# A delta-rule kernel: the chunk inverse begun with a block transposition on VectorE, its products stored compactly, and a new order on every engine

### Which function is being tuned?

```python
q = _l2norm(hidden @ Wq); k = _l2norm(hidden @ Wk); v = hidden @ Wv
q, k, v = (silu(causal_depthwise_conv(z, conv_z)) for z in (q, k, v))     # 4 taps
beta = sigmoid(hidden @ Wb)
g = -exp(A_log) * softplus(hidden @ Wfa @ Wfb + dt_bias)
def step(Sst, inp):                      # once for every token
    qt, kt, vt, gt, bt = inp
    Sst = Sst * exp(gt)[..., :, None]
    err = vt - einsum('bhk,bhkv->bhv', kt, Sst)
    Sst = Sst + bt[..., None, None] * kt[..., :, None] * err[..., None, :]
    return Sst, einsum('bhk,bhkv->bhv', qt, Sst)
gate = hidden @ Wga @ Wgb
out = (rmsnorm(attn) * rms_scale * sigmoid(gate)) @ Wo
```

### What was edited?

- The level 0 result (`start_turned`) is transposed by VectorE as a block transposition into SBUF (`natural0`); `first_natural` on TensorE and its copy on ScalarE are gone.
- Level 1's Y is not copied: VectorE adds the identity to it (`first_sum` into `yfirst`), and one product, `inverse_first`, opens the bank with `start_turned` x (identity + Y). So the identity part and the first level come out of one product.
- Y of levels 2 to 4 is stored compactly: only the half of the columns that is not zero has a place in PSUM and in `ysum`, and ScalarE copies 64 columns instead of 128. Level 5 has its own `ylast`.
- The order of the list of each engine, the slot offset of many operations, the PSUM banks and the semaphores are new. The PE list of a slot begins with level 2 of the inverse of the previous chunk; the inverse of a chunk runs over the boundary of a slot.

```diff
-L_BANK = (4, 7, 7, 2, 3, 2)
-Y_BANK = (None, 3, 7, 2, 3, 2)
-T_BANK, T5_BANK, DG_BANK, KT_BANK, VR_BANK, U_BANK, O_BANK, OT_BANK, WO_BANK, S_BANK, GT_BANK, Q_BANK, K_BANK, NN_BANK, V_BANK, F_BANK = 0, 3, 5, 1, 4, 7, 6, 4, 6, 3, 3, 1, 5, 6, 7, 2
+L_BANK = (7, 6, 7, 4, 1, 2)
+Y_BANK = (None, 3, 3, 5, 7, 6)
+T_BANK, T5_BANK, DG_BANK, KT_BANK, VR_BANK, U_BANK, O_BANK, OT_BANK, WO_BANK, S_BANK, GT_BANK, Q_BANK, K_BANK, NN_BANK, V_BANK, F_BANK = 0, 6, 6, 6, 2, 2, 3, 4, 6, 3, 4, 1, 5, 6, 7, 2
...
-        ysum = sb("ysum", [P, NL - 1, HC])
+        natural0 = sb("natural0", [P, UC])[:, :]
+        ysum = sb("ysum", [P, NL - 3, HC // 2])
+        yfirst = sb("yfirst", [P, HC])[:, :]
+        ylast = sb("ylast", [P, HC])[:, :]
+        id32 = sb("id32", [P, QUARTER])
...
# ScalarE
             def copy_y(l):
-                return eng.activation(ysum[:, l - 1], bank[Y_BANK[l]][:, 0:HC], ACT.Copy)
+                if l == NL - 1:
+                    return eng.activation(ylast, bank[Y_BANK[l]][:, 0:HC], ACT.Copy)
+                return eng.activation(ysum[:, l - 2], bank[Y_BANK[l]][:, 0:HC // 2], ACT.Copy)
...
# TensorE
-            def first_natural():
-                for u in range(G):
-                    for b in range(B):
-                        for j in range(2):
-                            last = eng.matmul(strip(bank[T_BANK][quarter(b, j)], u), block_of(start_turned, b, u, j),
-                                              block_of(id64, b, 0, j), start=(u == 0), stop=False, skip_group_check=True)
-                return last
...
             def inverse_y(p, l):
...
-                            last = eng.matmul(o[quarter(b, j), u, j * per:(j + 1) * per], block_of(pairs[:, l], b, u, j),
-                                              half(strip(natural[quarter(b, j), p], u), h, 0), start=True, stop=True)
+                            right = strip(natural[quarter(b, j), p], u) if l > 1 else block_of(natural0, b, u, j)
+                            last = eng.matmul(o[quarter(b, j), u], block_of(pairs[:, l], b, u, j), half(right, h, 0),
+                                              start=True, stop=True)
...
+            def inverse_first():
+                for u in range(G):
                     for b in range(B):
                         for j in range(2):
+                            last = eng.matmul(strip(bank[T_BANK][quarter(b, j)], u), block_of(start_turned, b, u, j),
+                                              strip(yfirst[quarter(b, j)], u), start=(u == 0), stop=False, skip_group_check=True)
+                return last
...
# VectorE
+            def turn_start():
+                return eng.transpose(natural0, start_turned)
+
+            def first_sum():
+                h = LEVELS[1]
+                own = id32[:, :].rearrange("p (o n t) -> p o n t", o=1, t=2 * h)[:, :, :, 0:h].broadcast_to((P, G, QUARTER // (2 * h), h))
+                return eng.tensor_tensor(yfirst.rearrange("p (u n t) -> p u n t", u=G, t=2 * h)[:, :, :, 0:h], own,
+                                         bank[Y_BANK[1]][:, 0:HC // 2].rearrange("p (u n t) -> p u n t", u=G, t=h), ALU.add)
...
# VectorE's slot, the two new operations
+                if 0 <= nm1 < NCK:
+                    turn_start().then_inc(natural0_ready, 1)
...
+                if 0 <= nm1 < NCK:
+                    after(y1_done, nm1 + 1)
+                    first_sum().then_inc(y1_ready, 1)
```

More of the change, by code:

```diff
@@ L402, in slot @@
[L402 to L412, removed]
+                    if n6 >= 29:
+                        after(kb_ready, n6 - 1)
@@ new lines, in slot @@
+                    eng.dma_start(bb[:, n6 % 2], beta_rows[n6:n6 + 1, :].broadcast_to((P, UN))).then_inc(in_beta[n6 % 2], 16)
+                if 0 <= n7 < NCK:
+                    after(f_done, n7 + 5)
+                    if n7 % NCH < G and n7 // NCH + 1 < NG:
+                        head_weights(n7 // NCH + 1, n7 % NCH)
+                if 0 <= n5 < NCK:
+                    if n5 % NCH == G and 1 <= n5 // NCH < NG - 1:
+                        eng.wait_ge(gate_done, n5 // NCH * NCH)
+                        gate_weights(n5 // NCH + 1)
+                        eng.wait_ge(wo_done, n5 // NCH * NCH)
+                        output_weights(n5 // NCH + 1)
@@ L413, in _ @@
+            for t in range(3, NCK + 7):
                 slot(t)
@@ L544, in slot @@
[L544 to L552, removed]
+                p, q = t % 2, 1 - t % 2
+                i5 = t - 5
+                n9 = t - 9
+                n10 = t - 10
+                n11 = t - 11
@@ new lines, in slot @@
+                if 0 <= n9 < NCK:
+                    after(dec_ready, n9 + 4)
+                    if n9 <= 1:
+                        after(queries_decayed1, n9)
+                    block_totals(q, 0, chunk(dec, n9 % NCH)).then_inc(totals1_ready, 1)
+                    after(totals1_ready, n9 + 1)
+                    block_totals(q, 1).then_inc(totals2_ready, 1)
+                if 0 <= i5 < NCK:
+                    after(q_tap3, i5)
+                    history_in_of(i5).then_inc(history_in, 1)
@@ new lines, in slot @@
+                if 0 <= n11 < NCK:
+                    if n11 == NCK - 2:
+                        early_inverse()
+                    after(osq_ready, n11 + 1)
+                    eng.tensor_tensor(ssq[:, 1], ssq[:, 0], eps_sum[:, :], ALU.add).then_inc(rms_sum, 1)
+                if 0 <= i5 < NCK:
+                    after(q_normed, i5 + 1)
+                    if i5 <= 5:
+                        after(v_copied, i5 + 1)
+                    after(history_in, i5 + 1)
+                    eng.tensor_copy(hist[:, i5 % G], pad[:, :, :, PW:]).then_inc(history_out, 1)
@@ L553, in _ @@
+                if 0 <= n11 < NCK:
+                    after(rms_sum, n11 + 1)
+                    eng.tensor_tensor(ssq[:, 2], ssq[:, 1], mhalf[:, :], ALU.pow).then_inc(rms_ready, 1)
+                if 0 <= n10 < NCK:
+                    after(turned4_ready, n10 + 1)
+                    place_blocks(p).then_inc(blocks_placed, 1)
+            for t in range(5, NCK + 11):
                 slot(t)
@@ L689, in slot @@
                 n3 = t - 3
-                if 0 <= n2 < NCK:
-                    after(kst_done, n2 + 1)
-                    eng.activation(kst, bank[KT_BANK][:, :], ACT.Copy).then_inc(kst_ready, 1)
+                if 0 <= im4 < NCK:
+                    after(z_clipped, im4 + 1)
+                    table(LN_EXP)
+                    eng.activation(zc, zc, ACT.Exp, bias=soft_max[:, :], scale=-1.0).then_inc(z_exp, 1)
                 if 0 <= n3 < NCK:
@@ L768, in slot @@
                     first_tap(0, im4).then_inc(q_tap0, 1)
+                if 0 <= n1 < NCK:
+                    after(y5_done, n1 + 1)
+                    copy_y(5).then_inc(y5_ready, 1)
+                if 0 <= n0 < NCK:
+                    after(natural1_done, n0 + 1)
+                    copy_natural(p).then_inc(natural1_ready, 1)
+                if 0 <= im4 < NCK:
                     if im4 <= 3:
@@ L824, in slot @@
                     eng.activation(gbi(kraw[:, 1]), chunk(qkv[:, 0], nm1 % NCH), ACT.Silu).then_inc(qraw_ready, 1)
+                if 0 <= n1 < NCK:
+                    after(kst_done, n1 + 1)
+                    eng.activation(kst, bank[KT_BANK][:, :], ACT.Copy).then_inc(kst_ready, 1)
+                if 0 <= im5 < NCK:
+                    if im5 == 0:
+                        ln_move(1, 1)
+                        decay_low(0)
+                        eng.wait_ge(chan_ready, 2)
+                    if im5 == 1:
+                        gate_low(0)
+                        decay_low(1)
+                    if im5 == 2:
+                        gate_low(1)
+                        table(LN_EXP)
+                        beta_exponent()
+                    if im5 == 3:
+                        beta_copies()
+                    after(f_done, im5 + 1)
+                    eng.activation(zc, bank[F_BANK][:, :], ACT.Relu, bias=clip[:, head_of(im5):head_of(im5) + 1], scale=-1.0).then_inc(z_clipped, 1)
+                    if im5 <= 3:
+                        after(history_out, im5)
+                    if im5 <= 3:
+                        after(v_tap2, im5)
+                    eng.activation(pad[:, 2, :, TAPS - 1:], two(bank[V_BANK]), ACT.Copy).then_inc(v_copied, 1)
+                if 0 <= n1 < NCK:
+                    if n1 == NCK - HALF + 1:
+                        early_squares()
+                    after(o_done, n1 + 1)
+                    square_output().then_inc(osq_ready, 1)
+                    if n1 == NCK - 1:
+                        ln_move(2, 0)
                 if 0 <= n0 < NCK:
@@ L1033, in inverse_last @@
                     for b in range(B):
-                        last = eng.matmul(strip(o[quarter(b, 0)], u), strip(ysum[quarter(b, 1), NL - 2], u),
+                        last = eng.matmul(strip(o[quarter(b, 0)], u), strip(ylast[quarter(b, 1)], u),
```

(187 more changed lines are left out.)

517 lines of the change are left out of this document (147 added, 370 removed).

### Where does the old version spend its time?

How to read it: one execution, slowest core, us unless ns; L and a number is a source line. 1 busy time by engine, 2 the same in 40 slices (tenths; PEclk the granted TensorE clock), 3 DMA queues, 4 the chain that set the end, 5 groups by cost and what they waited for, 6 DMA issues and landing times.

```text
span 892.5 us, 46474 instructions
## 1 busy us (share of the span) xinstructions
PE 812.4 (91%) x21034; PEld 568.4 (64%) x21034; DVE 727.2 (81%) x1489; ACT 696.6 (78%) x1844; POOL 158.0 (18%) x272
## 2 busy tenths in 40 slices
PE   3889558999999999999999989999999999898886
PEld 3634235667666766676667766666766667777765
DVE  6727488999988889999889988899899999868543
ACT  3245466999998889999899978899999889677641
POOL 8000011111111121111111121111111212111110
PEclk9989788999999999999999999999999999999998
DMA  6201122111111022121211121212111110000002
GB/s 157 84 24 48 42 90 60 60 60 40 39 39 36 15 58 58 56 60 39 74 40 39 60 59 60 60 39 74 39 39 40 39 25 30 15 17 5 5 1 47
DMA packets 33943, 41.80 MB, mean 47 GB/s; under 512 B 5266, under 2 KB 25044, under 8 KB 33748
## 3 DMA queue, kind: packets, MB, share of 16 engines
q1 hardware_dynamic: 33748, 38.85, 15.0%
HBM read 37.60 MB, written 1.25 MB: 44 GB/s over the span
## 4 chain that ended last, share of the span: by engine, by line
PE 83%; ACT 7%; DVE 4%; issue 3%; DMA 2%; SPq 0%; ACTq 0%; DVEq 0%
PE psum L943 19%; PE psum L1093 7%; PE psum L978 6%; PE psum L1013 5%; PE psum L1025 5%; PE psum L1058 4%; PE psum L1071 4%; PE psum L953 4%; PE psum L1065 4%; PE psum L1044 3%; PE psum L949 3%; PE psum L1051 3%; PE psum L1077 2%; PE psum L1082 2%; PE psum L969 2%
## 5 line engine op out<-in xcount | busy, mean ns | idle before, releaser
L1411 DVE SCALAR_TENSOR_TENSOR qkv<-pad,chan,qkv 128x512 f32<-128x512 f32 x288 | 207.8, 750 | 14.5 <-ACT qkv L655 14.2
L943 PE MATMUL psum<-hT,gw 128*128 128x512 f32 x384 | 193.4, 630 | 12.3 <-DVE pad L1408 11.4
L943 PEld LDWEIGHTS psum<-hT,gw 128*128 128x128 f32 x384 | 68.3, 197 | 75.3 <-issue 74.0
L1452 DVE TENSOR_TENSOR kq<-kq,tot 128x512 f32<-128x512 f32 x160 | 110.0, 688 | 0.0
L1467 DVE COPY_PREDICATED pairs<-masks,psum 128x256 f32<-128x256 uint8 x160 | 87.5, 547 | 25.2 <-PE psum L978 23.2
L501 POOL TENSOR_TENSOR inverse<-turned,corner 128x256 f32<-128x256 f32 x32 | 24.2, 756 | 342.4 <-DVE turned L1419 342.4
L633 ACT ACT_TABLE_LOAD x58 | 74.4, 1283 | 8.6 <-PE psum L1082 6.4
L1025 PEld LDWEIGHTS psum<-ysum,turned 32*32 32x32 f32 x3072 | 34.2, 108 | 72.8 <-issue 72.6
L1419 DVE STREAM_TRANSPOSE turned<-psum 128x128 f32<-128x128 f32 x128 | 39.9, 312 | 43.1 <-ACT natural L637 43.1
L1013 PEld LDWEIGHTS psum<-natural,pairs 32*32 32x32 f32 x4096 | 47.7, 107 | 40.6 <-issue 32.6
L978 PEld LDWEIGHTS psum<-kq,ks 128*32 128x32 f32 x4096 | 55.3, 112 | 26.1 <-issue 23.7
(11 more groups left out here) (175 smaller groups left out, 1784.3 us busy)
## 6 DMA issues: line engine op xcount, KB each, us to landing
rr<-norm_rows SPq DMA_DIRECT2D x32, 512.0 KB, 4.2
bb<-beta_rows SPq DMA_DIRECT2D x32, 256.0 KB, 3.4
gw<-in_L_attn_Wq SPq DMA_DIRECT2D x16, 128.0 KB, 3.9
gw<-in_L_attn_Wk SPq DMA_DIRECT2D x16, 128.0 KB, 3.8
gw<-in_L_attn_Wv SPq DMA_DIRECT2D x16, 128.0 KB, 3.7
gwo<-in_L_attn_Wo SPq DMA_DIRECT2D x4, 512.0 KB, 6.0
x<-in_L_attn_hidden_states SPq DMA_DIRECT2D x4, 256.0 KB, 4.4
gfb<-in_L_attn_Wfb SPq DMA_DIRECT2D x16, 64.0 KB, 4.1
```

The costliest lines, as they stand in the source:

```text
L943: last = eng.matmul(two(bank[to]), gw[:, t, kt, hh * D:(hh + 1) * D], two(hT[:, kt])[:, :, h * PW:(h + 1) * PW], start=(kt == 0), stop=(kt ...
L1411: return eng.scalar_tensor_tensor(out=piece(t, i), in0=pad[:, t, :, tap:tap + PW], scalar=tap_weight(t, tap, i), in1=piece(t, i), op0=ALU. ...
L1452: return eng.tensor_tensor(right, right, lower.rearrange("p (a n o) -> p a n o", a=1, o=1).broadcast_to((P, 2, HU // h, h)), ALU.mult)
```

### How long did it take before?

| | |
|---|---|
| time, median of 2 runs | 902.89 us (898.76 and 907.02) |
| the profiled execution's own time | 894.69 us |
| its span | 892.5 us |
| TensorE (PE) busy | 812.4 us, 91% |
| VectorE (DVE) busy | 727.2 us, 81% |
| ScalarE (ACT) busy | 696.6 us, 78% |
| GpSimd (POOL) busy | 158.0 us, 18% |
| mean busy share of the 16 DMA engines in the 40 slices | 0 to 6 tenths, 1 to 2 in the main part |
| chain that ended last | PE 83%, ACT 7%, DVE 4%, issue 3%, DMA 2% |

### What happened to the run time?

Faster: a run takes 3.5% less time than it did.

The kernel after takes 867.05 us (median of 11 runs, 862.76 to 873.86), the kernel before 901.13 us beside it (10 runs, 893.27 to 907.02): a ratio of 0.965, 95% interval 0.961 to 0.969. A second set of runs gave 861.36 against 894.46 us, ratio 0.968 (0.961 to 0.976). Every ratio here compares only those executions of each kernel that lie within about 1.5% of its quickest one, so it can differ from the quotient of the two medians (0.963 in the second set). The profiled execution of after took 866.7 us, with a span of 864.8 us; the profiled execution of before was one of the quick ones of its kernel (894.69 us), so the two spans differ by 27.7 us where the medians differ by 34.1 us.

A forecast was written before the change was run, and what follows sets the result against it. The prediction took TensorE to bound the kernel, busy 392.6 of 400 us between 300 and 700 us. It summed 902.9 - 12 (product removed) + 2 (VectorE waits) = 893 us, range 879 to 914.

The forecast's parts named there:

- within 2% of before: Whole kernel: time within 2% of before, chance 0.62; faster by over 2% 0.22, slower by over 2% 0.16.
- 12 us for one product taken off TensorE's list: TensorE's chain: removing `first_natural`, 32 matmul instructions, gives back 0.38 us in each of 32 slots, 12 us.
- 2 us for waits on VectorE: VectorE: slack per slot falls from 2.3 to 1.1 us; 2 us charged for waits this brings back.
- its way to a faster result: Inside one slot: a new order closing the 2.16 us gap could bring the kernel below 885 us.
- an estimate of 0.8: VectorE per slot: 128x256 transposition 0.6 us plus small sum out of PSUM 0.2 us, 0.8 us added.

The follow-up runs named there:

- the first experiments: Four kernels sharing 25 runs of before (892.72 us): new inverse start alone 893.56, SyncE's order alone 897.75, output projection moved 898.36, first product put back into after 880.93.

### Why was the prediction wrong?

The forecast was 893 us with a range of 879 to 914 us, within 2% of before as the likeliest case; the kernel took 867.05 us against 901.13 us. Its sum was the time before, less 12 us for one product taken off TensorE's list, plus 2 us for waits on VectorE. The term that failed is the first: the list became 0.65 to 0.70 us shorter in a full slot, not 0.38, and only because its order and the PSUM banks changed too.

**The main cause.** TensorE's list was what a full slot lasted, and it became shorter (a slot without a wait takes 23.07 us before and 22.37 us after), in an order and a bank layout that let the saving through. Over the 25 full intervals from one slot to the next this gave 16.8 us in the two profiles (585.8 and 569.0). The last six intervals, in which the pipeline drains, gave nothing (111.2 and 111.5), so a saving per slot does not count 32 times. The two parts of the change do not simply add up. With the new start of the inverse in the old order the kernel took 893.56 against 892.72 us: a wait of 0.35 us came up in every slot looked at, where the product of 0.38 us had been. With the product put back into the new order it took 880.93 against 892.72 us, ratio 0.986 (0.980 to 0.992), where the kernel after has 0.968 (0.961 to 0.976) in its second set of runs. So the new order with the full list is worth about 1.4%, and taking the product out of it about 1.8% more.

**The forecast took the product's 0.38 us off each of 32 slots, 12 us, "straight off the path".** As a property of the product this failed: in the old order it gave back 0.03 us a slot. The output projection that follows it writes PSUM bank 6, which still held the sums for the norms. With the product gone, ScalarE's logarithm of those sums ended 0.25 us after level 2, and TensorE went on 0.10 us later. The chain of waits of before showed only matmuls there, because the product was as long as the wait that it hid: the projection started 0.14 to 0.15 us after the logarithm in the 17 slots between 300 and 700 us. In the new order the step holds in its size: put back, the product lengthened the commonest interval by 0.30 us, from 22.37 to 22.67. The 1.8% of the whole kernel are 16 us, but the uncertainty of the two ratios together allows anything from about 8 to 25 us, so this does not contradict the 12 us. The one profile of that kernel had much of its extra time in the draining slots, with gaps and a low clock.

**Nothing was charged or credited for the order of TensorE's list.** The forecast took it as neutral. It moved the output projection from behind 32-row products to behind 512-column matmuls: 1.97 us became 1.73 us. Behind the short products the load of its first 128x128 weights ended 0.16 us after the last of them, and its first matmul took 0.45 us instead of 0.38. That is 0.24 of the 0.70 us. The inverse's other products gave 0.06 beyond the first one. But this too works only as part of the whole: with the projection moved alone in the old order it took 1.73 us, level 5's Y waited for ScalarE instead, the commonest interval was 23.22 us instead of 23.02, and the kernel took 898.36 against 892.72 us. The forecast did name a new order as its way to a faster result, but by closing a gap of 2.16 us seen inside one slot, and that is not where these 0.24 us come from.

**The forecast charged 2 us for waits that a fuller VectorE brings back.** VectorE gained 0.62 us a slot, against an estimate of 0.8: the transposition of 128x256 took 0.44 us, not twice the 0.31 us of the 128x128 one. It is 97 to 98% busy from 400 us on, and still the full slot follows TensorE: one product more on TensorE made it 0.30 us longer. From 300 to 700 us the chain has 20 us of VectorE, but TensorE stood still for VectorE for only 0.2 us. In the draining slots VectorE does count: from 700 to 780 us its convolution (`qkv`) is the first entry of the chain, at 14.7%.

What decided was not how busy VectorE was but which of its results TensorE waits for. In the old layout that showed: with the new start and the sums for the norms moved ahead of level 5, TensorE waited 0.41 us a slot until VectorE had read the attention output out of bank 6, the product's saving was lost again, and the kernel took 901.2 against 894.46 us. The same move with the old start had that wait in 2 of 17 slots and took 896.61 against 894.46 us. In the new layout the attention output lies in bank 3, and the projection stands ahead of the sums. What waits for the logarithm now is level 5's Y, behind the last product of level 4, the first Y, the gate and the transposition of the values, more than 2 us of TensorE's work (0.37 + 0.37 + 1.06 + 0.44).

**The filling of the pipeline was left out.** In the two profiles the first solve starts at 155.9 and 145.1 us. Over all profiles the old lists gave 148.2 to 155.9 us (six kernels) and the new ones 145.1 to 148.1 us (three), so 10.8 us overstates it. Part of the spread is clock: the three profiles at 155.0 us and above had a granted clock of 0.88 to 0.89 up to there, all others 0.91 or 0.92. Among those others the means are 149.6 and 146.4 us, some 3 us apart. The norms' load standing behind the store of beta may be a part of it; with that order alone changed the first solve came at 148.2 us, but the kernel took 897.75 against 892.72 us.

**What stays open.** The full slots give 17 us and the filling 3 to 11 us, of a difference of 34 us between the medians; the rest is not placed. Two things can hold some of it. The first is the granted clock, whose mean was 0.970 over the 25 runs of before of the first experiments, and 0.976 and 0.982 over the two sets of the kernel after. If all the missing clock were lost time, that would be 27 us before and 21 and 16 us after, so up to 6 or 11 us. The second is gaps inside a group of matmuls, where the list has no wait. They come in every profile, 1 to 2.6 us each, differ from one execution to the next, and the granted clock often falls after them, as here in the kernel before (columns: stretch, length, PE, PEld, DVE, ACT and POOL busy, PEclk, DMA share, GB/s):

```profile
520.00:524.00 4.00, 3.88 (x97) 2.26 (x96) 4.00 (x9) 3.61 (x8) 2.45 (x4) 1.00 1.01 262
524.00:526.30 2.30, 0.14 (x15) 0.10 (x14) 2.30 (x7) 1.43 (x5) 0.34 (x1) 1.00 0.13 33
526.30:530.00 3.70, 3.70 (x107) 2.55 (x109) 2.35 (x7) 2.57 (x6) 0.12 (x1) 0.77 0.02 4
```

The idle stretch is 524.0 to 526.2 us, right behind 4 us in which the DMA engines were full, and the clock is at its lower level (1.2 GHz) for part of the next one; that slot took 26.2 us. From 150 to 780 us the "issue" pieces of the chain of at least 0.3 us, which hold these gaps, sum to 12.3 us in the profile of before and to 8.9 and 7.7 us in the two of after, so fewer gaps are worth some 3 to 5 us there. Whether the change causes that, or chance does, two profiles cannot say. Nor was a kernel tried with the old lists and only the banks changed, so how the gain divides between the order and the banks is argued from the waits and not shown.

### What carries over to other kernels?

A chain that shows one engine's instructions back to back does not say that each of them can be removed for its length: before counting on it, look at what the next instruction waits for (a PSUM bank, a copy) and when that was ready; where it was ready only just before, the removed work was cover for a wait. Banks shared by results of several engines tie those engines into a ring, and a shortened list pays only if the ring is opened, by another bank or by moving the user of the bank far behind its reader. When work is moved to a nearly full engine, ask which of its results the bounding engine waits for, not only how busy it becomes. A chain that runs through another engine does not say that the bounding engine stood still meanwhile: read that from its own timeline.

### What did the runs show of the hardware?

- VectorE's block transposition does not take twice as long for twice the columns: 304 ns for 128x128 out of PSUM and 438 ns for 128x256 out of SBUF (the source differs too).
- The load of a 128x128 weight showed in front of a group behind short matmuls and not behind long ones: the projection's 8 instructions took 1.97 us behind 32-row products of 32 columns and 1.73 us behind matmuls of 512 columns, also when it was moved alone.
- TensorE started 0.10 us after the end of the ScalarE instruction (the logarithm) that its semaphore wait was for, in all 17 slots looked at in each of two kernels.
- A gap that the profile puts down to "issue" can be such a semaphore wait for another engine: 0.35 us in front of the projection. It can also lie inside a group without any wait, up to 2.6 us long. Of 19 gaps of 1.3 us or more that the nine profiles have between 150 and 780 us, 18 ended 1.2 to 1.5 us after a packet of the instruction queue did. The longest came with the DMA engines half to wholly busy in the 2 us before, one of 1.4 us with them one tenth busy, so full DMA engines are not needed for it.
